# Two stages' stores leave SyncE's queue: contract's go to ScalarE, expand's store of the sum of x and attended goes to GpSimd

## What was changed

In expand the store of `ut` is taken out of SyncE's loop and issued by GpSimd, right behind its addition, which it waits for. In contract the store of `out` is taken out of SyncE's loop and issued by ScalarE: behind the shift of chunk t ScalarE waits for VectorE to be done with chunk t - 1 and issues the store of chunk t - 1. ScalarE's loop in contract, which was a loop of the hardware, is written out for that. The arithmetic, the transfers' sizes and the buffers are the same.

```diff
 def stage_expand(nc, e):
...
-                if 0 <= t < CH:
-                    after(sp, joined, 1, t, 1)
-                    sp.dma_start(u4[:, :, t * HB:(t + 1) * HB], ut[:, m, :].rearrange("c (b n) -> c b n", b=B)).then_inc(u_out[m], 16)
                 if 0 <= t - 1:
...
                 nc.gpsimd.tensor_tensor(ut[:, m], xin[:, m], tin[:, m], ALU.add).then_inc(joined, 1)
+                after(pool, joined, 1, t, 1)
+                pool.dma_start(u4[:, :, t * HB:(t + 1) * HB], ut[:, m, :].rearrange("c (b n) -> c b n", b=B)).then_inc(u_out[m], 16)
...
 def stage_contract(nc, e):
...
-                if 0 <= t - 1:
-                    o = (m - 1) % U
-                    after(sp, done, NT, t)
-                    for r0, rows, row, k in pieces(t - 1):
-                        here, there = slice(r0 * W, (r0 + rows) * W), slice(row * W, (row + rows) * W)
-                        sp.dma_start(o4[:, :, there], out[:, o, :, here]).then_inc(stored[o], 16)
...
-            def step(t, m, has):
-                act.wait_ge(loaded[m], arrived(t, m, G + 1))
-                for b in range(B):
-                    nc.scalar.activation(uin[:, m, b], uin[:, m, b], ACT.Identity, bias=shift[:, b:b + 1]).then_inc(shifted, 1)
-            pipeline(act, CH, U, 0, 0, step, tail=U)
+            for t in range(CH + 1):
+                m, o = t % U, (t - 1) % U
+                if t < CH:
+                    act.wait_ge(loaded[m], arrived(t, m, G + 1))
+                    for b in range(B):
+                        nc.scalar.activation(uin[:, m, b], uin[:, m, b], ACT.Identity, bias=shift[:, b:b + 1]).then_inc(shifted, 1)
+                if t > 0:
+                    after(act, done, NT, t)
+                    for r0, rows, row, k in pieces(t - 1):
+                        here, there = slice(r0 * W, (r0 + rows) * W), slice(row * W, (row + rows) * W)
+                        nc.scalar.dma_start(o4[:, :, there], out[:, o, :, here]).then_inc(stored[o], 16)
```

## The program it belongs to

```python
tok = out @ wproj + tok                     # attention over overlapping 16 x 16 windows, "attended" when put together
x2 = acc * fh[None, None, :, None] * fw[None, None, None, :]
tok2 = x2.transpose(0, 2, 3, 1).reshape(b, h * w, c)
y = _layernorm(tok2, norm2_w, norm2_b)
y = _gelu(y @ fc1_w + fc1_b)                # 96 -> 192 channels
dw = jax.lax.conv_general_dilated(ymap, dw_w, ...)   # 5 x 5, each channel by itself
dw = _gelu(dw + dw_b[None, :, None, None])
y = y + dw.reshape(b, mlp, h * w).transpose(0, 2, 1)
tok2 = y @ fc2_w + fc2_b + tok2             # 192 -> 96 channels
```

## Baseline

| | us |
|---|---|
| median of 3 runs (lowest, highest) | 8907.05 (8905.11, 8909.07) |
| the profiled execution | 8926.16 |
| its span in the trace | 8924.6 |
| PE busy in the span | 7841.7 (88%) |
| DVE busy | 6046.0 (68%) |
| ACT busy | 4969.3 (56%) |
| POOL busy | 2028.6 (23%) |

### One profiled run, no edit

The page is one execution under the profiler, slowest core; times in us unless marked ns, Lnnn a source line. Parts: engine busy times, 40 slices in busy tenths (PEclk is TensorE's granted clock), DMA queues, the critical chain, the costliest instruction groups (busy, mean ns, idle before and its releaser), DMA issues. The chain is left out here.

```text
span 8924.6 us, 169622 instructions
## 1 busy us (share of the span) xinstructions
PE 7841.7 (88%) x49333; PEld 3835.7 (43%) x49333; DVE 6046.0 (68%) x12076; ACT 4969.3 (56%) x7652; POOL 2028.6 (23%) x2821
## 2 busy tenths in 40 slices
PE   2997999999999999999698889998787899979998
PEld 0334555555555555555222225554222344434444
DVE  6336777777777777777444436665444788868887
ACT  2994777777777777777467752222111344434443
POOL 0002344444444444443333322221000000000000
PEclk9998999999999999999899989999888899989999
DMA  7673333333333333332599979999999221112211
GB/s 270 199 209 93 106 109 119 121 108 108 107 120 121 109 108 107 120 117 86 148 276 287 290 238 302 307 310 277 286 283 272 62 56 45 47 50 56 56 52 33
DMA packets 1122688, 1376.94 MB, mean 154 GB/s; under 512 B 122498, under 2 KB 930626, under 8 KB 1103810
## 3 DMA queue, kind: packets, MB, share of 16 engines
q1 hardware_dynamic: 855424, 1149.91, 43.7%
q0 software_dynamic: 30672, 110.12, 4.7%
q10 hardware_dynamic: 236530, 116.22, 4.4%
HBM read 605.70 MB, written 483.26 MB: 122 GB/s over the span
## 5 line engine op out<-in xcount | busy, mean ns | idle before, releaser
L659 DVE TENSOR_REDUCE at_mx<-at_psS 128x2 f32<-128x512 f32 x2888 | 1890.7, 685 | 111.4 <-PE at_psS L484 40.4
L582 ACT ACTIVATE at_pr<-at_psT 128x1024 f32<-128x1024 f32 x1444 | 1440.2, 1025 | 468.1 <-PE at_psT L494 468.0
L484 PE MATMUL at_psS<-at_ks,at_qs 96*128 96x256 bf16 x5776 | 1002.0, 275 | 47.0 <-DVE at_mx L659 3.2
L494 PE MATMUL at_psT<-at_qs,at_ks 98*128 98x256 bf16 x5776 | 875.6, 274 | 42.4 <-DMA at_qs<-at_nmt 41.8
L1204 PE MATMUL cv_ps<-cv_hin,cv_band 128*128 128x390 f32 x2304 | 773.8, 495 | 80.3 <-POOL cv_band L1192 70.4
L506 PE MATMUL at_psO<-at_pr,at_vs 128*32 128x256 f32 x11552 | 774.7, 386 | 2.1 <-ACT at_pr L582 2.1
L1242 DVE TENSOR_TENSOR cv_z<-cv_d,cv_hin 64x1152 f32<-64x1152 f32 x384 | 549.7, 1432 | 294.5 <-ACT cv_d L1221 288.5
L484 PEld LDWEIGHTS at_psS<-at_ks,at_qs 96*128 96x128 bf16 x5776 | 481.8, 98 | 551.8 <-DVE at_mx L659 428.6
L1327 PE MATMUL ct_ps<-ct_zin,ct_w 96*96 96x512 f32 x1024 | 565.8, 716 | 168.5 <-DVE ct_out L1356 138.0
L1632 ACT ACTIVATE cl_fsq<-cl_ps_p 128x512 f32<-128x512 f32 x512 | 303.6, 593 | 693.5 <-PE cl_ps_p L1505 693.4
L494 PEld LDWEIGHTS at_psT<-at_qs,at_ks 98*128 98x128 bf16 x5776 | 529.7, 97 | 264.7 <-issue 203.1
(11 more groups left out here) (216 smaller groups left out, 13328.6 us busy)
## 6 DMA issues: line engine op xcount, KB each, us to landing
at_qs<-at_parts SPq DMA_DIRECT2D x2166, 64.0 KB, 2.5
at_ks<-at_parts SPq DMA_DIRECT2D x2166, 64.0 KB, 2.5
cv_hin<-hidden SPq DMA_DIRECT2D x192, 594.0 KB, 5.5
hidden_sum<-cv_z ACTq DMA_DIRECT2D x192, 576.0 KB, 6.9
ct_zin<-hidden_sum SPq DMA_DIRECT2D x126, 768.0 KB, 14.9
hidden<-ex_hida SPq DMA_DIRECT2D x72, 1056.0 KB, 5.7
at_ys<-y_normed POOLq DMA_DIRECT2D x152, 384.0 KB, 5.4
stats_xin<-x SPq DMA_DIRECT2D x24, 2048.0 KB, 7.2
```

The lines of the kernel that those rows point to most:

```text
L484: mm = nc.tensor.matmul(psS[:, u % 2, (h % 2) * TOK:(h % 2 + 1) * TOK], qs[0:KQ, m, h, b * TOK + nt * P:b * TOK + nt * P + P], ks[0:KQ, m, ...
L494: mm = nc.tensor.matmul(psT[:, u % 2, h % 2, kt * TOK:(kt + 1) * TOK], ks[0:KM, m, h, b * TOK + kt * P:b * TOK + kt * P + P], qs[0:KM, m, ...
L582: nc.scalar.activation(pr[:, u].rearrange("p h k n -> p h (k n)"), psT[:, u % 2, :, :], ACT.Exp).then_inc(t_exp, 1)
L659: nc.vector.tensor_reduce(mx[:, 2 * hp:2 * hp + 2, b * 2 + nt], psS[:, u % 2, :].rearrange("p (h k) -> p h k", h=2), AX.X, ALU.max).then_i ...
```

## A guess before measuring

Contract was taken as bound by transfers on SyncE's one queue, expand as a loop waiting for loads behind stores. Terms -34 - 16 = -50 us took the profiled 8926.16 to 8876 us, carried to the median as 8857 us; range 8795 to 8930 us.

## On the chip

About level: a run takes 0.38% less time than it did.

| | us |
|---|---|
| the changed kernel, median of 8 runs (lowest, highest) | 8884.77 (8879.99, 8901.96) |
| the kernel before, run beside it, median of 8 runs (lowest, highest) | 8915.81 (8901.04, 8948.01) |
| ratio, with its 95% interval | 0.9962 (0.9946 to 0.9979) |
| the profiled execution, its span | 8901.96, 8900.4 |

The change makes the kernel faster by 0.2 to 0.5%. By the ratio, the 8907.05 us of the first runs become 8873 us (8859 to 8888); the forecast was 8857 us.

What follows compares the result with a forecast made beforehand.

Steps and rivals of the forecast that it cites:

- Contract, -34 us: Contract's stores issued from ScalarE: the interval falls from 11.18 to 10.60 us over 59 chunks, -34 us.
- a store costs 0.71 us a chunk now ... 1.23 of its 1.94 us are hidden already: Contract: 11.18 us intervals against 10.47 us for loads alone, so one queue already hides most of a store's 1.94 us.
- the best stretch of 10.08 us: Contract: four chunks in a row, each with its store, at 10.08 us, no slower than loads alone; the interval's lower bound.
- The shares of conv: Contract's interval scaled by conv's two queues, 108.9% of the engines' time, against contract's 103.2%: 10.60 us.
- VectorE's waits as a consequence: Contract: VectorE's 332 us of waiting for stores to land follow from the full queue and are no second limit.
- Expand, -16 us: Expand's sum stores issued from GpSimd: -6 us over 44 chunks and -10 us where hida goes out twice.
- The 0.94 us: Expand: 15.07 us usually from hida store's issue to the sum against 14.13 us; the difference ascribed to the sum's store.
- -10 us: Expand's eight chunks where hida goes out twice, the queue full throughout: 1.28 us gained each.
- The sign that it named, 14.1 to 14.8 us from hida to the sum: Expand's profile after should show 14.1 to 14.8 us from a hida store's issue to the sum.
- Left out: the clock: Expand: seven slow chunks, read as lower-clock stretches, could go, 38 us; kept out of the sum, put into the range.
- Nothing changes: Rival for both stages: engines' time is full either way, expand's store only moves; 8907 us, chance 0.20.
- Stores from a second queue cost more: Rival, mainly contract: stores take turns with loads on every engine, costing over 0.71 us; 8934 to 9002 us, chance 0.18.

## Looking back

### Why the prediction was partly right

- *Contract, -34 us.* The direction and the mechanism (loads and stores overlap more from two queues) held; its size is 42 us (26 to 58) by contract's part alone. Its working did not hold. The step "a store costs 0.71 us a chunk now ... 1.23 of its 1.94 us are hidden already" failed: I took the first four intervals, 10.47 us, for the loads' own pace, but a run without stores gives 9.27 us at 255 GB/s, not 228, so that the one queue hid next to nothing (a store cost 1.91 of 1.94 us, at least 1.60 by the other profiles). The picture of engines that drift apart and read faster while others write had nothing to explain. There was more to gain than I thought, and the best stretch of 10.08 us was a store at 0.81 us, not a free one.
- *The shares of conv.* The scaling by 108.9% failed too: the two queues fill 103.7%, and the interval still fell to 10.43 us, below the forecast 10.60. That the sizes nearly met is chance. At a share of 1.03 contract moved 275 GB/s before and 294 now, and at 1.05 the loads alone 255: the share says that the engines are busy, not how much they move. Why two queues move more in the same busy time, no row shows; one queue with the store ahead of the loads was not run.
- *VectorE's waits as a consequence.* Right as far as the time tells: with eight buffers they vanish and the ratio is 1.0002. A gain of up to 13 us is not excluded.
- *Expand, -16 us.* Failed. The 0.94 us that I "put on the store of the sum" were not its price: without the store the waits are 91.1 us against 95.7, and the stretch from hida to the sum 14.80 us in the median, not 14.1. It filled a gap between the landing of the loads and the start of hida's store, which my reading of the share 0.92 as "full" overlooked; 0.08 of 979 us are 78 us, 1.2 us a chunk. Where hida goes out twice, -10 us was forecast; there the waits rose instead, from 6.2 to 9.4 us at the longest. By the time, expand's part is worth nothing (0.9994). The forecast missed the centre of the measurement by 16 us, the size of this term. The sign that it named, 14.1 to 14.8 us from hida to the sum, tells nothing: the median is 14.77 us with the change, but the unchanged loop has 14.72 to 15.03.
- *Left out: the clock.* Chunks of 17 us and more: 15 before, 19 after, but 15 to 20 in the nine profiles of the unchanged loop. Nothing of it is the change's as far as these show.
- *The rivals.* "Nothing changes" fell for contract, and was right for expand in its own words, that the store only moves from one place of the period to another. The rule of the Trainium skill, "DMA: Bandwidth & Descriptors", section "Issuing engines are not separate DMA queues", is borne out in its first half: both queues share the same engines, 84.5 + 19.2%. Its second half, that only issue time is saved, does not fit: 0.75 us a chunk were saved, although SyncE issues without a break in contract before and after, and with three queues too. Its issues grow as long as the full queue makes them, so that the time of the store's issue, 2.1 us in the median, is no measure of a saving; a run that changes the issue time alone was not made. "Stores from a second queue cost more" fell: the price went from 1.91 to 1.16 us, not up. As a picture of expand it was closer: GpSimd's store beside late loads does lengthen VectorE's wait, 9.06 us against 5.79 with the store back on SyncE, though the time does not show it.

### What to carry to other kernels

Before moving a store to another queue, find what it costs where it stands by a run that leaves it out: in contract it cost 1.6 to 1.9 us and the second queue saved some third of it, in expand it cost next to nothing, and there was nothing to save. In expand's one queue the store waited its turn behind loads that somebody needs and slipped into the gap behind them by itself; from a second queue it ran beside them, which helped in contract, where transfers are the bound throughout, and in expand lengthened the wait for late loads. The first intervals of a stage were a poor measure of its steady pace, and so was a single profile of it.

### What the runs showed of the hardware

- The same 768 KB store cost contract 1.60 to 1.91 us in the loads' queue (five profiles), 1.14 to 1.31 us in ScalarE's (three), and by one profile each 0.87 us in GpSimd's and 1.41 us there when issued late, always with the engines at over 100% of their time by the records.
- The issue of that store took SyncE 2.1 us in the median, in the queue that was full of loads, and ScalarE 0.32 us.
- Contract's first four intervals (9.36 to 10.54 us in the profiles of the eleven kernels whose loads are all SyncE's and whose stores go on in the loop) are longer than the 9.27 us that loads alone take in the steady state; the four first of the run without stores took 9.50 us.
- The unchanged loop of expand took 930 to 961 us from one profile to the next, a spread of nearly the whole gain of this change.
